# One more batch of FFN's y turned on VectorE, and two orders changed, in a cross-attention and FFN kernel

### What does this kernel compute?

```python
# attention: 32 heads of 128
x = rmsnorm(ln(x), ln_weight)
q, k, v = x @ w_q.T, ctx @ w_k.T, ctx @ w_v.T
p = where(mask, softmax(where(mask, q @ k.T + position_bias, -inf)), 0)
x = x0 + ln(x0) + (p @ v) @ w_out.T
# FFN with routed adapters: E=8, DK=32, R=16
y = ln(x)
w = softmax(((y @ Wq.T) * (y @ Wk.T)).sum(over DK) / sqrt(DK))    # over 8 experts
u = w * (y @ A.T)                                                 # 128 tokens x (8*16)
out = x + y @ W.T + b + u @ Bm
```

### What was edited?

FIRST_ROOM_Y goes from 2 to 1: y of batch 1 is turned in squares on VectorE and goes through DRAM, and its four TensorE transposes go. VectorE's order there changes: the turn of batch 1 stands ahead of the low part of batch 0, and the low part of the routing weight `fk` stands directly behind that, ahead of the statistics of batch 2. SyncE issues the first two loads of K ahead of the last spill. TensorE turns the routing of the last batch ahead of the adapters of batch 6, and VectorE takes its low part ahead of the result of batch 6.

```diff
@@ -317,7 +317,7 @@
             return ps_o[s % 2] if s < HEAD_TURNS else (ps[0], ps[2])[(s - TAIL_TURNS) % 2]
 
 
-        FIRST_ROOM_Y = 2
+        FIRST_ROOM_Y = 1
 
         def y_trip(b):
 
@@ -443,15 +443,16 @@
                     sp.dma_start(resid[:, bs, :], x[bs].rearrange("b p d -> p b d")).then_inc(x_in[half], 16)
                 if n < Q0 - 1:
                     spill(n + 1, 0)
+                else:
+
+                    for cell in range(4):
+                        sp.wait_ge(spilled[0][cell], 16)
+                    sp.wait_ge(x_lo_done, 1)
+                    sp.wait_ge(x_summed, 1)
+                    load_k(0)
+                    load_k(1)
                 spill(n, 3)
 
-
-            for cell in range(4):
-                sp.wait_ge(spilled[0][cell], 16)
-            sp.wait_ge(x_lo_done, 1)
-            sp.wait_ge(x_summed, 1)
-            load_k(0)
-            load_k(1)
             sp.wait_ge(x_summed, 4)
             load_bias(0)
             load_bias(1)
@@ -526,6 +527,7 @@
                     load_turned(s - 1)
                 if j == 3 and LAST_EARLY + 3 + g < PAIRS:
                     load_kraw(LAST_EARLY + 3 + g)
+            turn_y(1)
             turn_y(2)
             for b in range(B - 1):
                 if b + 3 < B:
@@ -842,7 +844,8 @@
                     copy(slot, ps_yt[:, :].rearrange("p (c t) -> p c t", c=C)).then_inc(yt_hi, 1)
                 else:
                     act.wait_ge(probs_turned[b % 2], 16 * y_load(b))
-                    act.wait_ge(w_done, b - 1)
+                    if b >= 2:
+                        act.wait_ge(w_done, b - 1)
                     copy(slot.rearrange("p b (c q) -> p b c q", c=P // SQUARE), turned_y(b)).then_inc(yt_hi, 1)
 
             yt_high(0)
@@ -1170,16 +1173,16 @@
 
             def normalised(b):
                 dve.wait_ge(f_rstd, b + 1)
-                if b in (2, 3):
-                    dve.wait_ge(yt_done, b - 1)
-                elif b >= 4:
+                if b == 2:
+                    dve.wait_ge(yt_done, 1)
+                elif b >= 3:
                     dve.wait_ge(blocks_turned, y_trip(b) - 2)
                 nc.vector.tensor_scalar(y_sb[b % 2], resid[:, b, :], mean_var[:, b, 0:1], rstd[:, b:b + 1],
                                         ALU.subtract, ALU.mult).then_inc(y_done, 1)
 
             def turn_y(b):
                 dve.wait_ge(y_done, b + 1)
-                dve.wait_ge(blocks_out, 64 * (y_trip(b) - (1 if b < FIRST_ROOM_Y + 2 else 2)))
+                dve.wait_ge(blocks_out, 64 * (y_trip(b) - 2))
                 nc.vector.transpose(blocks_t[:, b % 2, :].rearrange("p (k b q) -> p k b q", k=P // SQUARE, b=C),
                                     y_sb[b % 2].rearrange("p (b k c) -> p k b c", b=C, c=SQUARE)).then_inc(blocks_turned, 1)
 
@@ -1214,10 +1217,11 @@
             at_low(BLOCKS - 1)
             add_output(BLOCKS - 3, (1,))
             normalised(1)
+            turn_y(1)
             yt_low(0)
+            sub(fka_lo[:, :, 0:E * DK], fk_raw, fka_hi[:, :, 0:E * DK]).then_inc(fka_lo_done, 1)
             dve.wait_ge(o_added, 2 * (BLOCKS - 2))
             normalise(2)
-            sub(fka_lo[:, :, 0:E * DK], fk_raw, fka_hi[:, :, 0:E * DK]).then_inc(fka_lo_done, 1)
             normalised(2)
             turn_y(2)
             normalise(3)
@@ -1267,9 +1271,10 @@
                     op0=ALU.mult, op1=ALU.mult).then_inc(u_done, 1)
                 if b == 0:
                     add_output(BLOCKS - 1)
+                if b == B - 1:
+                    u_low(b)
                 if b > 0:
                     result(b - 1)
-            u_low(B - 1)
             for part in range(2):
                 result(B - 1, part, slice(D // 2 * part, D // 2 * (part + 1)))
 
@@ -1490,8 +1495,6 @@
 
             def y_transposes(b):
                 pe.wait_ge(y_done, b + 1)
-                if b > 0:
-                    pe.wait_ge(yt_lo, b)
                 for c in range(C):
                     m = pe.transpose(ps_yt[:, P * c:P * (c + 1)], y_sb[b % 2][:, P * c:P * (c + 1)], ident[:, :])
                 m.then_inc(yt_done, 1)
@@ -1527,7 +1530,6 @@
             output(BLOCKS - 3, (1,))
             y_transposes(0)
             output(BLOCKS - 2)
-            y_transposes(1)
             pe.wait_ge(fq_lo_done, 1)
             def first_parts(b):
                 pe.wait_ge(yt_lo, b + 1)
@@ -1561,14 +1563,15 @@
                     pe.matmul(ps_w[b % 2][:, :], yh, fw_lo[:, c, :], start=False, stop=False)
                     m = pe.matmul(ps_w[b % 2][:, :], yl, fw_hi[:, c, :], start=False, stop=False)
                 m.then_inc(w_done, 1)
+                if b == B - 1:
+                    pe.wait_ge(u_done, b + 1)
+                    pe.wait_ge(ut_lo, b)
+                    pe.transpose(ps_ut[:, 0:P], u_sb[b % 2], ident[:, :]).then_inc(ut_done, 1)
                 if b > 0 and b != B - 2:
                     add_adapters(b - 1)
                 if b == 0:
                     output(BLOCKS - 1)
-            b = B - 1
-            pe.wait_ge(u_done, b + 1)
-            pe.transpose(ps_ut[:, 0:P], u_sb[b % 2], ident[:, :]).then_inc(ut_done, 1)
-            add_adapters(b)
+            add_adapters(B - 1)
 
 
 def kernel(x, ctx_4096, mask_BxSxS2_bk0, L0_xattn_position_bias, L0_xattn_ln_weight, L0_xattn_w_q,
```

### What does the profiler show before the change?

The page is one execution under the profiler, slowest core; times in us unless marked ns, Lnnn a source line. Parts: engine busy times, 40 slices in busy tenths (PEclk is TensorE's granted clock), DMA queues, the critical chain, the costliest instruction groups (busy, mean ns, idle before and its releaser), DMA issues.

```text
span 826.0 us, 12667 instructions
## 1 busy us (share of the span) xinstructions
PE 819.4 (99%) x4198; PEld 698.1 (85%) x4198; DVE 591.0 (72%) x982; ACT 386.7 (47%) x957; POOL 264.5 (32%) x239
## 2 busy tenths in 40 slices
PE   9999999999999999999999999999999999999998
PEld 7888888888888888888888888888888888888997
DVE  6865835845857787777777777767776777688873
ACT  5643633542552355845444544454445444473221
POOL 0000000000000002955555555555555555352221
PEclk9999999999999999999999999999999999999999
DMA  8446546748976446476766666667656655750331
GB/s 307 182 153 207 171 153 212 214 153 183 225 262 190 145 159 232 142 234 187 208 204 185 183 209 204 179 192 210 205 168 203 208 169 173 236 191 1 80 113 64
DMA packets 126464, 150.67 MB, mean 182 GB/s; under 512 B 13120, under 2 KB 80576, under 8 KB 126144
## 3 DMA queue, kind: packets, MB, share of 16 engines
q1 hardware_dynamic: 126400, 149.87, 59.3%
HBM read 97.91 MB, written 51.91 MB: 181 GB/s over the span
## 4 chain that ended last, share of the span: by engine, by line
PE 98%; DMA 1%; issue 0%; SPq 0%; ACT 0%; DVEq 0%; DVE 0%
PE ps L1324 18%; PE ps L1326 18%; PE ps L1325 18%; PE ps L1466 7%; PE ps L1468 7%; PE ps L1467 7%; PE ps L1432 7%; PE ps L1377 7%; PE ps L1517 1%; PE ps L1516 1%; PE ps L1515 1%; PE ps L1562 1%; PE ps L1561 1%; PE ps L1560 1%; PE ps L1335 1%; PE ps L1333 1%
## 5 line engine op out<-in xcount | busy, mean ns | idle before, releaser
L639 ACT ACTIVATE part<-ps 128x512 f32<-128x512 f32 x138 | 82.6, 598 | 294.7 <-PE ps L1326 294.7
L545 POOL TENSOR_TENSOR probs<-probs,row_scale 128x512 f32<-128x512 f32 x64 | 67.5, 1055 | 183.0 <-DVE row_scale L1160 182.8
L545 POOL TENSOR_TENSOR bias_mask<-room,mask_neg 128x512 f32<-128x512 f32 x64 | 74.3, 1162 | 123.1 <-DMA room<-bias 123.1
L1466 PE MATMUL ps<-wo_hi,at_hi 128*128 128x512 f32 x256 | 102.4, 400 | 0.0
L790 ACT ACTIVATE probs<-probs,neg_max 128x128 f32<-128x128 f32 x256 | 99.1, 391 | 3.2 <-DVE neg_max L1143 3.1
L1468 PE MATMUL ps<-wo_hi,at_lo 128*128 128x512 f32 x256 | 100.2, 391 | 0.0
L1467 PE MATMUL ps<-wo_lo,at_hi 128*128 128x512 f32 x256 | 99.6, 389 | 0.0
L1102 DVE TENSOR_TENSOR resid<-ps,resid 128x512 f32<-128x512 f32 x128 | 84.9, 684 | 18.5 <-PE ps L1468 18.4
L1324 PE MATMUL ps<-wide_hi,kw_hi 128*128 128x512 f32 x224 | 96.5, 431 | 0.0
L1326 PE MATMUL ps<-wide_hi,kw_lo 128*128 128x512 f32 x224 | 87.9, 392 | 0.0
L1325 PE MATMUL ps<-wide_lo,kw_hi 128*128 128x512 f32 x224 | 87.5, 391 | 0.0
(11 more groups left out here) (137 smaller groups left out, 1697.5 us busy)
## 6 DMA issues: line engine op xcount, KB each, us to landing
k_room<-stage SPq DMA_DIRECT2D x64, 256.0 KB, 2.2
v_room<-stage SPq DMA_DIRECT2D x64, 256.0 KB, 2.6
room<-k_room SPq DMA_DIRECT2D x64, 256.0 KB, 2.9
room<-v_room SPq DMA_DIRECT2D x64, 256.0 KB, 3.4
turn_room<-blocks_t SPq DMA_DIRECT2D x248, 64.0 KB, 1.8
probs_t<-turn_room SPq DMA_DIRECT2D x62, 256.0 KB, 3.9
kraw<-wqk SPq DMA_DIRECT2D x30, 512.0 KB, 5.0
room<-wv SPq DMA_DIRECT2D x16, 512.0 KB, 5.9
```

Of the source, the lines that this page charges most:

```text
L545: return nc.gpsimd.tensor_tensor(o, a, b, op)
L639: return nc.scalar.activation(o, i, ACT.Copy)
L1466: pe.matmul(ps_o[i][:, :], ah, wh, start=(h == 0), stop=False)
```

### How fast was the old version?

| what | value |
|---|---|
| time, median of 3 | 826.46 us (826.29 to 827.05) |
| the profiled execution, its own time and its span | 827.87 us, 826.0 us |
| busy TensorE, VectorE, ScalarE, GpSimd | 99%, 72%, 47%, 32% |
| granted clock of TensorE, mean | 0.999 |
| chain that ended last | PE 98%, DMA 1% |
| first output matmul of block 63 in the chain | at 769.26 us |
| low part of K's FFN weight (part to wide_lo, 128x1024) | at 762.04 us, 1.22 us |
| first turn of y in squares (line 1183) | at 764.28 us, 0.71 us |

### Did it help?

The edit hardly moved the run time (-0.14%).

| | before | after |
|---|---|---|
| time, median of 17 runs each, side by side | 826.53 us (826.02 to 827.71) | 825.52 us (824.85 to 826.69) |
| ratio | | 0.9986, 95% interval 0.998 to 0.9992 |
| the profiled execution: its time, its span | 827.87 us, 826.0 us | 825.79 us, 824.0 us |

What follows compares the result with a forecast made beforehand. TensorE, busy 99% of the span, was taken to bound the kernel; 0.33 + 0.44 + 0.63 = 1.40 us saved gave about 825.05 us, 8 times in 10 between 824.2 and 826.2.

Steps and rivals of the forecast that it cites:

- Four transposes off TensorE: FFN's second batch: its four transposes, 0.44 us of the chain, leave TensorE; VectorE turns the batch, which returns through DRAM.
- The last routing ahead of adapter 6: At the end: the copy runs under adapter 6; 0.47 plus 0.27 less 0.11 us for the transpose gives 0.63 us.
- K's loads ahead of the last spill: At the first scores: K's first loads go out earlier, so 0.33 us of waiting for the load should vanish.
- VectorE 1.9 us late behind the moved subtraction: VectorE before y @ W: block 62's addition comes near 767.7 us, needed near 768.8; routing has about half a microsecond left.
- the way to the other side: VectorE's margin fails; TensorE stalls on addition, routing or y's round trip, about 2 us: 827.0 us; slower given 0.08.

### Why was the prediction right or wrong?

The change made the kernel 1.01 us faster (825.52 against 826.53 us, ratio 0.9986), where 1.40 us was forecast: the time lay in the range, the gain was over-estimated by 0.4 us. The main cause of the gain is TensorE work and a TensorE hole taken away in the FFN: the four transposes of y's second batch, and the last routing turned ahead of the adapters of batch 6. With K's loads put back and only these two kept the ratio was 0.9989 (0.9981 to 0.9998), the same as that of the full change run again, 0.9989 (0.998 to 0.9998), each against the kernel before on the same chip.

**Four transposes off TensorE, forecast 0.44 us: right.** From the start of the first batch's transposes to y @ W passed 7.05 us after, 7.45 before; in the five executions with y changed it was 7.01 to 7.05, in the three without 7.44 and 7.45. No run had this part alone; with it and the last routing 0.82 us were won by the medians, with the last routing alone 0.43.

**The last routing ahead of adapter 6, forecast 0.63 us to the end: mis-sized.** TensorE won what was forecast: with this part alone the stretch from y @ W to the last matmul's end was 0.64 us shorter. But the step "gives 0.63 us" took the last matmul for the end. The store of batch 6 and the first of batch 7 now leave 0.43 us apart instead of 1.21 us, and from the last matmul to the end of the span pass 3.19 to 3.25 us instead of 3.03. So this term is about 0.43 us; the part alone measured 0.43 us by the medians (ratio 0.9992, 0.9983 to 1.0).

**K's loads ahead of the last spill, forecast 0.33 us that "should vanish": the step that failed.** The wait did go: the first scores followed at once, and the trace won about 0.28 us there. What the step left out is that SyncE's whole order moves up with these loads, the bias loads with it. In the first profiled execution of the change GpSimd's mask additions therefore ran over VectorE's subtractions, which took 3.33 us instead of 2.36, and TensorE lost 0.83 us on a late sum. In the second one the overlap came later, hit GpSimd alone (3.10 us instead of 2.29), and cost TensorE nothing. Over the runs K's loads alone showed no gain: ratio 1.0 (0.9991 to 1.0008), an interval in which a gain of 0.3 us would not be seen. With GpSimd held until the subtractions were done the full change ran at 825.11 us beside 825.92 us, but the two traces do not show the overlap as the source of that. With the bias loads put behind K's third and fourth load the overlap went too, but the masks came so late that TensorE waited 1.7 us, and the kernel took 826.97 us. How often the overlap stalls TensorE stays open.

**VectorE 1.9 us late behind the moved subtraction, with half a microsecond of margin: the margin held, the lateness was over-estimated.** The addition of block 62 began at 765.73 us instead of 765.89, with TensorE 1.1 us earlier up to the transposes, so VectorE was 0.9 us late and not 1.8. The profile of before shows the reason: the subtraction of 1.22 us (the low part of the routing weight) ran there while VectorE waited for GpSimd's inverse root of batch 2, which took 1.46 us beside it. With the subtraction moved away the inverse root took 0.55 us, and from the variances of that batch to its normalising passed 0.82 us instead of 1.73. So most of what the move cost came back there. TensorE had no wait in this stretch, and the way to the other side, a stall of about 2 us, did not come about.

**The sum.** About 0.42 for y, 0.43 at the end and 0.28 at K's loads, where nothing stalls, would be 1.13 us; 1.01 was measured. What is missing is well within the interval.

**The two spans.** The 2.0 us between the profiled spans would have flattered the forecast. 1.2 us of it lay before 8.4 us, where one of the first context loads happened to take longer in the execution before. Only the shift of matched matmuls showed this.

### What carries over to other kernels?

A load moved up in a queue's program order pulls up all that stands behind it; look at which engine those loads wake and what its neighbour does at that moment. When the last compute is shortened, count to the landing of the last store: results that come closer together leave through one queue. For differences of one microsecond in 800, compare matched instructions in the two traces and not the spans.

### What did the runs show of the hardware?

- GpSimd's mask additions and VectorE's subtractions, each with two inputs in SBUF, slowed each other, and which one paid depended on who began first. With GpSimd beginning in the first of two subtractions VectorE took 3.33 us and GpSimd 3.80 (2.36 and 2.29 apart): the first subtraction kept its 1.23 us and the second, begun behind the first addition, took 2.19. With GpSimd beginning in the second one, VectorE took 2.36 and GpSimd 3.10 to 3.14. VectorE's sum with one input in PSUM took 0.68 us beside a mask addition as without one.
- Even a GpSimd operation on 128x1 went from 0.55 to 1.46 us beside a VectorE subtraction of 128x1024.
- The same two bias loads of 128 KB woke GpSimd 2.4, 3.2 to 3.9 or 6.2 us behind the issue of the first, the last time behind 1 MB of other loads.
- The first context loads alone move the whole run: TensorE waited at the first passes for 1.0 us in the execution before, and in those of the other kernels between nothing and 0.9 us.
